# Query stage of a fused layer: gate product and all square sums on VectorE, x added by accumulating transfers

**Profiler page.** The page is one execution under the profiler, slowest core; times in us unless marked ns, Lnnn a source line. Parts: engine busy times, 40 slices in busy tenths (PEclk is TensorE's granted clock), DMA queues, the critical chain, the costliest instruction groups (busy, mean ns, idle before and its releaser), DMA issues.

```text
span 644.4 us, 8208 instructions
## 1 busy us (share of the span) xinstructions
PE 467.0 (72%) x2612; PEld 365.6 (57%) x2612; DVE 490.3 (76%) x1075; ACT 263.4 (41%) x413; POOL 214.3 (33%) x146
## 2 busy tenths in 40 slices
PE   0899988859998677873000011899999999999970
PEld 0688876625554344442000011779989989989970
DVE  6799975962789999999988894796866867866410
ACT  2689986904433455544353000442332332332200
POOL 1022322001397373655501323301451451351040
PEclk9999998987998778879555555799999999999995
DMA  9999887033233456435494001200110120110010
GB/s 284 302 268 146 120 128 110 1 91 106 58 101 102 168 173 220 164 134 179 183 387 141 1 0 44 59 1 4 64 59 18 59 59 18 59 59 25 17 58 9
DMA packets 36646, 67.27 MB, mean 104 GB/s; under 512 B 4099, under 2 KB 24710, under 8 KB 36486
## 3 DMA queue, kind: packets, MB, share of 16 engines
q1 hardware_dynamic: 23174, 47.48, 21.6%
q0 software_dynamic: 13440, 19.38, 15.1%
HBM read 33.15 MB, written 23.92 MB: 89 GB/s over the span
## 4 chain that ended last, share of the span: by engine, by line
PE 51%; DVE 29%; issue 7%; DMA 4%; ACT 3%; POOL 1%; SPq 1%; DVEq 1%; ACTq 0%; POOLq 0%
PE ps L1381 16%; PE ps L1395 16%; PE ps L1242 8%; DMA rows<-in_x 4%; PE ps L1216 4%; DVE stats L919 3%; DVE qmax L895 2%; DVE mixed L943 2%; PE ps L1366 2%; DVE arena L1084 2%; ACT vabs L593 2%; PE ps L1229 2%; DVE small L737 2%; DVE arena L1040 1%; DVE arena L1043 1%
## 5 line engine op out<-in xcount | busy, mean ns | idle before, releaser
L1216 PE MATMUL ps<-wq_s,arena 128*128 128x256 f32 x288 | 86.0, 449 | 17.9 <-ACT arena L618 17.9
L674 ACT ACTIVATE act_out<-ps,b_s 128x512 f32<-128x512 f32 x72 | 49.6, 689 | 90.4 <-PE ps L1381 90.4
L1216 PEld LDWEIGHTS ps<-wq_s,arena 128*128 128x128 f32 x288 | 60.0, 221 | 37.6 <-ACT arena L618 22.0
L1395 PE MATMUL ps<-w_hi,hid_hi 128*128 128x256 f32 x288 | 81.3, 282 | 0.0
L1395 PE MATMUL ps<-w_hi,hid_lo 128*128 128x256 f32 x288 | 80.7, 280 | 0.0
L1395 PE MATMUL ps<-w_lo,hid_hi 128*128 128x256 f32 x288 | 80.7, 280 | 0.0
L493 POOL DMA_INDIRECT got<-token_table,idx_get x36 | 37.3, 1037 | 129.5 <-DVE res L1163 104.5
L1242 PE MATMUL ps<-wv_s,vabs 128*128 128x265 f32 x288 | 69.1, 395 | 0.0
L1242 PEld LDWEIGHTS ps<-wv_s,vabs 128*128 128x128 f32 x288 | 54.8, 195 | 9.4
L1381 PE MATMUL ps<-ln_hi,w_hi 128*128 128x512 f32 x144 | 58.1, 403 | 2.4 <-ACT ln_lo L687 1.2
L464 POOL TENSOR_TENSOR rows<-rows,gate 128x1024 f32 (+1 forms) x17 | 46.1, 2715 | 40.3 <-DVE gate L907 40.3
(11 more groups left out here) (181 smaller groups left out, 958.0 us busy)
## 6 DMA issues: line engine op xcount, KB each, us to landing
rows<-bv_s POOLq DMA_DIRECT2D x18, 530.0 KB, 5.5
token_table<-rows SPq DMA_DIRECT2D x18, 530.0 KB, 4.0
rows<-in_x SPq DMA_DIRECT2D x18, 512.0 KB, 5.2
arena<-in_x SPq DMA_DIRECT2D x18, 512.0 KB, 4.1
out_tokens<-vabs SPq DMA_DIRECT2D x18, 512.0 KB, 5.3
arena<-in_inv_basis SPq DMA_DIRECT2D x18, 256.0 KB, 3.3
w_raw<-in_w SPq DMA_DIRECT2D x2, 1024.0 KB, 6.3
arena<-in_fwd_basis SPq DMA_DIRECT2D x1, 1242.0 KB, 11.5
```

Source lines behind the costliest of these rows:

```text
L674: act.activation(act_out[:, t % 4, :], ps[:, 2 + t % 2, :], ACT.Gelu_apprx_tanh, bias=b1_s[:, t:t + 1]).then_inc(s5_gelu, 1)
L1216: ins = pe.matmul(o, lhs[:, h * CHUNK + j * P:h * CHUNK + (j + 1) * P], w[:, h, :], start=False, stop=j % 2 == 1 and h == HALVES - 1)
L1395: ins = pe.matmul(o, x[b][:, t, js], w[:, t, :], start=t == 0 and x is hid_hi and w is w2_hi, stop=last)
```

**Old kernel.**

| What | Value |
|---|---|
| Median of 3 runs | 645.91 us |
| The profiled execution, its own time | 646.24 us |
| Span in the trace | 644.4 us |
| Busy over the span: TensorE, VectorE, ScalarE, GpSimd | 467.0, 490.3, 263.4, 214.3 us |
| Starts of the sum L943, one a step | 168.5, 190.0, 218.43, 247.82, 277.19 and 304.67 us |
| Period of a full step, 218.43 to 247.82 us | 29.4 us |
| Starts of the last maximum (L895) of steps 0 and 1 | 166.92 and 185.53 us, 18.6 us apart |
| L943, L945, L723, L725, L727, L735, L737, L931 of the step from 218.43 us | 2.65, 2.21, 1.22, 1.24, 2.60, 1.00, 2.54, 1.86 us: 15.3 us |
| L723, L725, L727, L735, L737, L931 of the last tokens, from 323.94 us | 0.17 us each |
| A pair of square sums on VectorE (L890) | 1.29 us |
| Last gate to first operation of the selection | 304.08 to 326.71 us |
| Transfer of x into the rows in the first stage, issue to landing, median | 5.2 us |
| Accumulating transfer of the bias (L454), issue to landing, median | 5.5 us |

**Computes.**

```python
fuse_Query = _conv1x1(FQ, Wq, bq).reshape(B, C, H * W)
fuse_Q_mask = fuse_Query.reshape(B * H, C * W)
Fuse_Q_mask = jnp.max(fuse_Q_mask, axis=0, keepdims=True)
...
mask_KQ = jax.nn.softmax(mask_KQ, axis=0)      # over one batch: all ones
...
mask = (mask_KQ @ Fuse_Q_mask).reshape(B, C, H, W)
fuse_Value = _conv1x1(fuse, Wv, bv)
return fuse_Value + fuse_Value * mask
...
x = x + _L0_conv_ref(_ln_c(x), ...)
t = _to_tokens(x)
t = t + _L0_ffn_ref(_ln_t(t), ...)             # top half of the tokens by router weight
```

**Change tried.** The gate product moves from GpSimd to VectorE (gate_mult), third 2 after the statistics of the third before it in the order; the square sums of third 2 move from GpSimd to VectorE too. x is no longer loaded into buffers of its own: after each gate product GpSimd issues a transfer that reads x from memory and adds it onto the rows in place. The statistics wait for that transfer; those of third 2 are taken one step earlier than before in VectorE's order (k - 1 instead of k - 2), with the moments behind them.

```diff
@@ -397,37 +392,17 @@
                 sp.wait_ge(s3_ri, HALVES * (THIRDS * (k - 1) + b + 1))
                 sp.dma_start(inv[b], inv_basis[b, bass.ds(k, 1)].rearrange("k p s n -> p (k s) n")).then_inc(inv_in[b], 16)
 
-            def load_x(k, b):
-                if not isinstance(k, int) or k >= 1:
-                    sp.wait_ge(s3_x1, THIRDS * (k - 1) + b + 1)
-                sp.dma_start(x_again[b], x_v[b, bass.ds(k, 1)].rearrange("k p n -> p (k n)")).then_inc(x_back[b], 16)
-
-            sp.wait_ge(s2_done, 1)
-            for b in range(THIRDS):
-                load_x(0, b)
-            for b in range(THIRDS):
-                load_inv(1, b)
-            for b in range(THIRDS):
-                load_inv(2, b)
-                load_x(1, b)
-            load_inv(3, 0)
-            load_inv(3, 1)
-            load_inv(3, 2)
-            for b in range(THIRDS):
-                load_x(2, b)
+            for k in range(1, 4):
+                for b in range(THIRDS):
+                    load_inv(k, b)
             with sp.Fori(4, STEPS) as k:
 
                 load_inv(k, 0)
                 load_inv(k, 1)
                 store_rows(k - 4)
                 load_inv(k, 2)
-                load_x(k - 1, 0)
-                load_x(k - 1, 1)
                 store_base(k - 4)
-                load_x(k - 1, 2)
             store_rows(STEPS - 4)
-            for b in range(THIRDS):
-                load_x(STEPS - 1, b)
             store_base(STEPS - 4)
             with sp.Fori(STEPS - 3, STEPS) as k:
                 store_rows(k)
@@ -458,29 +433,14 @@
                 for b in range(THIRDS):
                     value_bias(k, b)
 
-            def gate_add(k, b):
-                pool.wait_ge(s3_gate, k + 1)
-                r = rows[:, b, bass.ds(TPC * k, TPC), 0:C].rearrange("p j (g m) -> p j g m", m=GROUPS)
-                pool.tensor_tensor(r, r, gate_of_third(b), ALU.mult).then_inc(s3_gated, 1)
-                pool.wait_ge(x_back[b], 16 * (k + 1))
+            def add_x(k, b):
                 pool.wait_ge(s3_gated, THIRDS * k + b + 1)
-                r = rows_by_step[:, b, bass.ds(k, 1), :, 0:C].rearrange("p k j c -> p (k j) c")
-                pool.tensor_tensor(r, r, x_again[b].rearrange("p (j c) -> p j c", c=C), ALU.add).then_inc(s3_x1, 1)
-
-            def pool_squares(k):
-                for h in range(HALVES):
-                    pool.wait_ge(s3_sq, HALVES * (THIRDS * k + THIRDS - 1) + h + 1)
-                    pool.tensor_tensor(squares[h][:, 0, :], squares[h][:, 0, :], squares[h][:, 1, :], ALU.add).then_inc(s3_psum, 1)
-
-            pool_squares(0)
-            pool.wait_ge(s1_biased, 16 * NCHUNK)
-            with pool.Fori(0, STEPS - 1) as k:
-                gate_add(k, 0)
-                pool_squares(k + 1)
-                gate_add(k, 1)
-                gate_add(k, 2)
-            gate_add(STEPS - 1, 0)
-            gate_add(STEPS - 1, 1)
+                pool.dma_start(rows[:, b, bass.ds(TPC * k, TPC), 0:C], x_v[b, bass.ds(k, 1)].rearrange("k p (j n) -> p (k j) n", j=TPC),
+                               accum_op=ALU.add).then_inc(x_back[b], 16)
+
+            with pool.Fori(0, STEPS) as k:
+                for b in range(THIRDS):
+                    add_x(k, b)
 
 
             pool.wait_ge(w_hi, 2)
@@ -609,10 +569,7 @@
 
             def roots_of(k, b):
                 for h in range(HALVES):
-                    if b < THIRDS - 1:
-                        act.wait_ge(s3_sum, HALVES * ((THIRDS - 1) * k + b) + h + 1)
-                    else:
-                        act.wait_ge(s3_psum, HALVES * k + h + 1)
+                    act.wait_ge(s3_sum, HALVES * (THIRDS * k + b) + h + 1)
                     if h == 0 and (not isinstance(k, int) or k >= 1):
                         act.wait_ge(s3_q, 2 * (THIRDS * (k - 1) + b + 1))
                     act.activation(mag[b][:, h * CHUNK:(h + 1) * CHUNK], squares[h][:, 0, :], ACT.Sqrt).then_inc(s3_mag, 1)
@@ -911,10 +868,7 @@
                 return rows[:, b, bass.ds(TPC * k + j, 1), :].rearrange("p k n -> p (k n)")
 
             def statistics(k, b):
-                if isinstance(k, int) and k == STEPS - 1 and b == THIRDS - 1:
-                    dve.wait_ge(s3_dx1, 1)
-                else:
-                    dve.wait_ge(s3_x1, THIRDS * k + b + 1)
+                dve.wait_ge(x_back[b], 16 * (k + 1))
                 for j in range(TPC):
                     ins = dve.bn_stats(stats[:, TPC * b + j, :], row(k, b, j)[:, 0:C])
                 if b == THIRDS - 1:
@@ -947,17 +901,11 @@
                 dve.wait_ge(s3_mix, n + 2)
                 dve.tensor_tensor(by_steps(logit, k), mixed[:, 0, :], mixed[:, 1, :], ALU.add).then_inc(s3_mix, 1)
 
-            def gate_add_last():
-
-                k, b = STEPS - 1, THIRDS - 1
-                dve.wait_ge(s3_gate, STEPS)
-                dve.wait_ge(s1_biased, 16 * NCHUNK)
-                r = rows[:, b, TPC * k:TPC * (k + 1), 0:C]
-                r4 = r.rearrange("p j (g m) -> p j g m", m=GROUPS)
-                dve.tensor_tensor(r4, r4, gate_of_third(b), ALU.mult).then_inc(s3_dgated, 1)
-                dve.wait_ge(x_back[b], 16 * STEPS)
-                dve.wait_ge(s3_dgated, 1)
-                dve.tensor_tensor(r, r, x_again[b].rearrange("p (j c) -> p j c", c=C), ALU.add).then_inc(s3_dx1, 1)
+            def gate_mult(k, b):
+                if b == 0:
+                    dve.wait_ge(s3_gate, k + 1)
+                r = rows[:, b, bass.ds(TPC * k, TPC), 0:C].rearrange("p j (g m) -> p j g m", m=GROUPS)
+                dve.tensor_tensor(r, r, gate_of_third(b), ALU.mult).then_inc(s3_gated, 1)
 
             def router(k):
                 dve.wait_ge(s3_mix, 3 * (k + 1))
@@ -972,20 +920,10 @@
             def stage3(k, query=True, value=True, weigh=True, ahead=True):
 
 
-                if not query and value:
-                    statistics(k - 2, THIRDS - 1)
-                    moments(k - 2, EPS_T, s3_stats, N3)
-                    gate_add_last()
-                for b in range(THIRDS):
-                    if query:
-                        if b + 2 < THIRDS:
-                            add_squares(k, b + 1)
-                        elif ahead and b == THIRDS - 1:
-                            add_squares(k + 1, 0)
+                for b in range(THIRDS):
+                    if query and (ahead or b + 1 < THIRDS):
+                        add_squares(*later(k, b, 1))
                     if weigh:
-                        if b == 0 and (query or not value):
-                            statistics(k - 2, THIRDS - 1)
-                            moments(k - 2, EPS_T, s3_stats, N3)
                         if b == 1:
                             tails(k - 2)
                     if query:
@@ -997,6 +935,13 @@
                 if query:
                     gate_of(k)
                     router_parts(k)
+                    gate_mult(k, 0)
+                    gate_mult(k, 1)
+                if value:
+                    statistics(k - 1, THIRDS - 1)
+                    moments(k - 1, EPS_T, s3_stats, N3)
+                if query:
+                    gate_mult(k, 2)
 
             add_squares(0, 0)
             stage3(0, value=False, weigh=False)
```

More of the change, by code:

```diff
@@ L237, in layer_kernel @@
                                for at_, step, count, dt in ((256, 2 * C, 2, f32), (1280, C, 3, bf16), (2048, 2 * C, 2, f32)))
-        x_again = [words(3072 + 1024 * b, 1024) for b in range(THIRDS)]
         squares = [words(6144 + 1024 * h, 1024).rearrange("p (r n) -> p r n", r=2) for h in range(HALVES)]
@@ L297, in layer_kernel @@
         s3_sum = sem("s3_sum")
-        s3_psum = sem("s3_psum")
         s3_mag = sem("s3_mag")
@@ L305, in layer_kernel @@
         s3_gated = sem("s3_gated")
-        s3_x1 = sem("s3_x1")
-        s3_dgated = sem("s3_dgated")
-        s3_dx1 = sem("s3_dx1")
         s3_stats = sem("s3_stats")
```

**Predicted.** VectorE bounds the query stage: 29.4 - 14 + 6 + 1 = about 22 us a step, 23 with TensorE's wait. Four steps gain 25 us, second step loses 1, tail gains 2: 26 off 645.9, so 620 us, range 608 to 631.

**Outcome.** Change in run time: -2.6%.

The changed kernel takes 628.9 us (median of 4 runs, 628.35 to 629.52), the kernel before 645.75 us beside it: a ratio of 0.9738, 95% interval 0.9725 to 0.9750, or 16.9 us less. That lies inside the range, 9 us above the predicted 620.

What follows compares the result with a forecast made beforehand.

Steps and rivals of the forecast that it cites:

- The main cause: VectorE was held up by GpSimd's arithmetic: Full steps of the query stage: about 14 us of each 29.4 us is VectorE held up by GpSimd, and goes.
- The price of the new work: VectorE per step: three gate products at 1.55 us and a square-sum pair at 1.3 us, 6 us; transfer issues under 1 us.
- TensorE's wait at the end of a step, taken as 1 us: Step end: three products and statistics stand ahead of the next square sums; 1 us allowed, making the step 23 us.
- The tail, taken as a gain of 2 us: Tail: some 5 us less stretching and one addition less, against a late last transfer of about 6 us; gains 2 us.
- The second step's loss of 1 us: Second step of the query stage: it loses 1 us to VectorE's added products.
- The rival: late transfers of x, with waits in every step and 650 us: Every step: accumulating transfers sharing rings land 10 us or more late, VectorE waits, kernel 650 us; chance of slower 0.05.

**Why the prediction was right, and where it was 9 us too low.**

- **The main cause: VectorE was held up by GpSimd's arithmetic. Right.** The prediction said that GpSimd's arithmetic stretched small VectorE operations by 14 us in a step, and that this goes with the change. Before, eight small operations of 128x12 elements took 1.00 to 2.65 us each in a step, 15.3 us together, beside GpSimd's products and sums, and 0.17 to 0.23 us each undisturbed. One product of GpSimd ran from 218.24 to 221.05 us, the VectorE sum beside it from 218.43 to 221.08 us. With the change the same sum takes 0.17 us. VectorE's busy time in a full step went from 27.98 to 20.42 us, although it took on 4.6 us of gate products (3.03 for two and 1.54) and 1.3 us of square sums: so 27.98 + 5.87 - 20.42 = 13.4 us of stretching went, against 14 forecast. The step shortened by only 4.2 us (29.39 to 25.17) because another limit took over, TensorE's wait at the end of the step (below). With useless products put back on GpSimd alone, VectorE's busy time in a step rose by 11.8 us and the kernel took 688.0 us instead of 628.9. With only the square sums of third 2 put back on GpSimd it took 630.06 us, so nearly all of the gain came with the rest of the change: the gate product, the addition of x with its transfers, and the order of the statistics. These were not measured apart. The Trainium skill, page "SBUF — State Buffer", section "Who interferes with whom", says that a VectorE instruction with two SBUF inputs contends with a GpSimd instruction that reads SBUF. The section "SBUF: two separate sides" of the same page of the Trainium skill adds that whichever of them starts first gets the shared pair of ports for the whole instruction. The trace agrees: GpSimd's product began first, and the sum ended 0.03 us after it, at 221.08 us. Two of the eight operations, both `tensor_scalar`, have one SBUF input, and they were held up as well (1.22 and 1.24 us against 0.17). The section "Who interferes with whom" of the Trainium skill's page also says that `tensor_reduce` never contends on trn2. A pair of maxima (qmax), begun at 232.33 us beside a GpSimd addition from 232.57 to 234.75 us, took 1.28 us in the kernel before; after the change such a pair takes 1.29 us, which agrees, though these maxima read PSUM and not SBUF.

- **The price of the new work: right.** 1.55 us for a gate product was 1.54 us, 1.3 us for a pair of square sums was 1.29 us. The transfers that GpSimd issues, given under 1 us a step, cost VectorE next to nothing: in the steps its small operations take 0.17 to 0.22 us beside the issues of 1.28 us, in the tail at most 0.31 us.

- **TensorE's wait at the end of a step, taken as 1 us: the step that failed.** The prediction let VectorE's work (22 us) set the step and added 1 us, 23 in all. VectorE's work came out lower, at 20.4 us, and the step still lasted 25.2: it is set by a chain through three engines. The square sums of the next step's third 1 are ready for VectorE from 212.7 us but begin at 221.43, behind the gate block that the change made longer; the root and the query product wait for them. TensorE idles for 4.83 us and then runs eight matmuls in 3.68 us instead of 1.99 at the lower clock, 1.7 us more: about 6.5 us in all. With only those sums moved ahead of the gate products the step took 21.4 us, 3.8 us less, and the kernel 614.24 us; a wait of 1.57 us and eight slow matmuls (3.40 us) remained, and VectorE is busy in 19.95 of these 21.4 us. So four steps gained 16.1 us where 25 were forecast, and these 9 us are the miss. The tail came out 2.7 us worse than forecast, and the first step, the second and the stages behind 3.2 us better; that these two nearly cancel is luck.

- **The tail, taken as a gain of 2 us: wrong, it lost 0.7.** The sum was 5 us less stretching and 1.2 us for an addition less, against 6 us for a last transfer. Taken as they stand these terms give 0.2 us and not 2, and the two gate products that VectorE takes over in the tail, 3.0 us, have no term. The four stretched operations there (2.64, 1.87, 1.29 and 2.09 us, now 0.17 to 0.31) gave back 7.1 us, and VectorE's busy time fell from 21.8 to 16.5 us. That and a little more was lost to the statistics waiting for the last transfers of x, 6.0 us over three waits. These three transfers share the DMA engines with stores, at a share of 0.99, and took 8.3 to 10.8 us from issue to landing. Without the transfers the tail took 17.3 us instead of 23.6.

- **The second step's loss of 1 us** was 0.2 us. TensorE is busy for the whole of this step in both kernels (19.80 of 19.80 us, 19.96 of 19.96), so VectorE's new products are not on its path. The prediction put 18.6 us between the first two gates; that is the distance of the last maxima of the first two steps, and the gates lie 19.8 us apart.

- **The rival: late transfers of x, with waits in every step and 650 us.** It did not come about: leaving all transfers out left the full step at 25.3 us, and VectorE waited for a transfer only in the tail. Nor do these transfers share a queue with the stores and basis loads, as the rival had it: GpSimd's go by q0, SyncE's by q1, and what they share is the DMA engines.

**What to carry to other kernels.**

When tiny VectorE operations take one to three microseconds in one place and 0.17 in another, look at what GpSimd does at the same moment; moving its elementwise work onto VectorE can lower VectorE's own busy time. Before adding work to an engine that serves others, find in its order the small instruction that another engine is waiting for and put that first: here the place of two 0.65 us sums a step was worth 14.7 us, nearly as much as the whole change (16.9 us). A sum of busy times bounds a step from below only; the time between "input ready" and "turn in program order" on each hop of the loop shows what it can be longer by (here 4.83 us of idle TensorE). The idle time was paid for a second time in clock: the eight matmuls behind it took 3.68 us instead of 1.99.

**What the runs showed of the hardware.**

The accumulating transfers of x took more of the DMA engines' time than the plain loads of the same 512 KB did. The queues of the two kernels, before and then after:

```profile
q1 hardware_dynamic: 23174, 47.48, 21.6%
q0 software_dynamic: 13440, 19.38, 15.1%
...
arena<-in_x SPq DMA_DIRECT2D x18, 512.0 KB, 4.1
```

```profile
q0 software_dynamic: 22944, 28.82, 25.4%
q1 hardware_dynamic: 20582, 38.04, 17.3%
...
rows<-in_x POOLq DMA_DIRECT2D x18, 512.0 KB, 8.8
```

The same 9.44 MB left q1 (2,592 packets; 21.6% of 644.4 us less 17.3% of 626.7 us, so 1.7 us of all 16 engines for each load) and came to q0 (9,504 packets; 25.4% of 626.7 us less 15.1% of 644.4 us, so 3.4 us each). That is twice the engine time, in pieces of 1 KB instead of about 4 KB, and landing took 8.8 us instead of 4.1. With the 18 transfers left out and all else kept, q0 took 15.6% of 622.9 us, which again makes 3.4 us for each. How much of it is the size of the pieces, how much the accumulation and how much other traffic was not separated; the plain load of x into the same rows and with the same layout, in the first stage, landed after 5.3 us. In the steps nothing waited for it. Without the transfers the tail was 6.3 us and the kernel 5.3 us shorter.
